# Attention inside an adaLN block: scores computed once and transposed, against scores computed twice in 32-row tiles

## The chip, the core and the metric

The kernel runs on one NeuronCore of a Trainium2 chip. TensorE (PE) multiplies matrices and writes to eight PSUM banks of 128x512 float32; VectorE (DVE), ScalarE (ACT) and GpSimd (POOL) work on elements; SyncE (SP) issues DMAs. Each engine runs its own instructions in order and waits on semaphores. The metric is the device time of one execution in microseconds (us).

## The reference, cut to what matters

There are 8 batches of 128 tokens with 128 features. For each batch:

```python
plan = sinkhorn(x, r, c)                    # 31 dependent steps, 128x128 per batch
Q, K, V = plan @ W.T + b                    # 16 heads of 8 features
attn = softmax(Q @ K.T / sqrt(8))           # 16 heads x 128 queries x 128 keys
x = x + (attn @ V) @ Wo.T + bo
h = modulated(x)                            # a 128x128 product for each batch
x = x + ffn(layernorm(h))                   # one of 8 experts per token, and a shared one
```

Everything is float32. The attention output of all batches must be there before the tokens are sorted to experts.

## The kernel before

It has four stages. First the Sinkhorn iteration. Then the projections of q, k and v for two halves of four batches. Then attention, which is what the change replaces. Last come layer norm, routing and the expert layers.

Attention runs in 32 units, one for each batch and group of four heads. A unit is `t`, and the loops on PE, VectorE, ScalarE and GpSimd are written out in the same order of `t`.

- Masking: a head has only 8 features, so q and k are masked to keep heads apart. ScalarE makes four copies of q for each half, one per group of heads (`qT_group`, line 542). VectorE and GpSimd make four copies of k (`kT_head`, lines 908 and 463).
- Scores: one float32 product with 128 contraction rows and 512 columns makes 128 queries against 4 heads x 128 keys (line 658). In the trace a float32 product is two matmul instructions ("x2").
- VectorE takes the row maxima (line 916) and subtracts them (line 923). ScalarE takes the exponential (line 554).
- PE transposes the four 128x128 tiles (line 669). ScalarE copies them out twice, as float16 and as float32 (line 319), and GpSimd makes the remainder in float16 (line 470).
- PE multiplies with v, split in three bfloat16 parts with a column of ones for the denominator: 8 short products of 27 columns (line 684).
- Once per batch, VectorE adds the parts and divides. PE transposes, applies the output weights (line 729) and the modulation (line 737). VectorE adds the residual (line 969) and takes the statistics (line 963).

The helper `due(t, lag)` says at which unit a batch's later steps come. SyncE issues loads at the start, is then idle until the tokens are stored (line 345), and issues nothing within attention.

## Time and profile before

| | us |
|---|---|
| median of 3 runs | 247.69 |
| lowest, highest | 247.25, 247.77 |
| the profiled execution | 246.65 |
| its span, first to last instruction | 244.9 |
| Sinkhorn and its preparation | about 0 to 104 |
| projections | about 104 to 113 |
| attention | about 113 to 179 |
| routing and experts | about 179 to 245 |

A row of groups gives the line, engine, operation, what it writes and reads with shapes, its count, busy time, the mean ns of one, and the idle time ahead of it with what ended it. "PEld" is the loading of stationary operands; it runs beside the matmuls. A queue row (SPq) is the time that an engine takes to issue a DMA. An engine's busy share says little by itself; what counts is which wait ends last.

### The profile page before, as it was taken

The numbers are of one execution on the slowest core, as the hardware profiler recorded it, in microseconds if no ns is written. First come the engines' busy times: TensorE is split into PE (matmuls) and PEld (weight loads), VectorE is DVE, ScalarE is ACT, GpSimd is POOL, SyncE is SP. The second block draws the span as 40 slices with busy tenths as digits, with TensorE's granted clock in tenths as the row PEclk, the third lists the DMA queues.
The fourth block names the chain that finished last, engine by engine and source line by source line (L and its number), as shares of the span: only waits on it lengthen the run. The fifth ranks groups of instructions, "written<-read, shape, count | busy, mean of one in ns | idle before, by whom it ended". The sixth has DMA issues, their size and how long they took to land.

```text
span 244.9 us, 7151 instructions
## 1 busy us (share of the span) xinstructions
PE 167.9 (69%) x2312; PEld 130.3 (53%) x2312; DVE 158.8 (65%) x553; ACT 103.6 (42%) x284; POOL 133.5 (55%) x280
## 2 busy tenths in 40 slices
PE   0116666566665666598999999994847889995700
PEld 0115555555555555474666666764535378984500
DVE  0586676666766667748999999996675955552100
ACT  4841000010000100149899999998332205563400
POOL 3263333333333333589598977666130177888884
PEclk9999999999999999999999999998555999999965
DMA  7995869200000000000000000000002044234333
GB/s 183 250 388 45 35 35 31 9 0 0 0 0 0 0 0 0 0 3 1 3 0 3 0 3 0 4 1 0 3 0 72 14 95 102 33 44 47 32 34 30
DMA packets 10526, 9.18 MB, mean 37 GB/s; under 512 B 1312, under 2 KB 10016, under 8 KB 10256
## 3 DMA queue, kind: packets, MB, share of 16 engines
q1 hardware_dynamic: 6832, 6.51, 15.2%
q0 software_dynamic: 2640, 1.98, 7.0%
q10 hardware_dynamic: 1040, 0.52, 0.8%
q8 instruction: 7, 0.11, 0.2%
q14 instruction: 7, 0.06, 0.1%
HBM read 6.97 MB, written 3.02 MB: 41 GB/s over the span
## 4 chain that ended last, share of the span: by engine, by line
PE 29%; issue 27%; POOL 23%; DVE 10%; POOLq 4%; ACT 2%; DMA 2%; SPq 1%; DVEq 0%; ACTq 0%
PE bank L658 10%; POOL out_dram L491 9%; PE bank L669 4%; POOL u_now L403 3%; POOL u_diff L407 3%; POOL u_diff L405 3%; POOL u_prev L412 2%; POOL block_rows L481 2%; PE bank L684 2%; DMA modT_sb<-modT_dram 2%; PE bank L634 2%; PE bank L708 1%; POOLq L401 1%; PE bank L773 1%; DVE shifted L923 1%
## 5 line engine op out<-in xcount | busy, mean ns | idle before, releaser
L470 POOL TENSOR_TENSOR probsT<-probsT 128x512 f16<-128x512 f32 x32 | 37.0, 1160 | 14.3 <-ACT probsT L319 14.2
L619 PE MATMUL bank<-inv,kr 128*128 128x1 bf16 (+1 forms) x744 | 24.8, 166 | 22.6 <-DVE inv L877 16.7
L525 ACT ACTIVATE moved_each<-bank 128x8 f32<-128x8 f32 x31 | 5.5, 178 | 76.1 <-PE bank L628 76.1
L619 PEld LDWEIGHTS bank<-inv,kr 128*128 128x128 bf16 x744 | 22.2, 104 | 25.2 <-DVE inv L877 19.2
L319 ACT ACTIVATE probsT<-bank 128x512 f16<-128x512 f32 x64 | 34.7, 604 | 0.0
L658 PE MATMUL bank<-kT_head,qT_group 128*128 128x512 f32 x64 | 34.0, 616 | 0.7 <-DVE shifted L923 0.7
L403 POOL TENSOR_TENSOR u_now<-r_sb,inv 128x8 f32<-128x8 f32 x31 | 7.2, 231 | 41.4 <-DVE inv L877 39.6
L491 POOL DMA_INDIRECT out_dram<-block_out,scatter_index x15 | 23.5, 1570 | 4.6 <-issue 4.6
L669 PEld LDWEIGHTS bank<-ident,probs 128*128 128x128 f32 x128 | 15.7, 141 | 18.0 <-ACT probs L554 9.1
L481 POOL DMA_INDIRECT block_rows<-token_rows_dram,gather_index x15 | 14.7, 980 | 18.3 <-DVE gather_index L1045 14.0
L619 PE MATMUL bank<-inv,kcT 128*128 128x1 bf16 (+1 forms) x744 | 24.2, 165 | 0.0
L880 DVE TENSOR_TENSOR inv<-inv 128x8 f32<-128x8 f32 x124 | 21.1, 170 | 4.3
L916 DVE TENSOR_REDUCE neg_max<-bank 128x4 f32<-128x512 f32 x32 | 21.9, 685 | 2.9 <-PE bank L658 2.7
L872 DVE TENSOR_TENSOR_SCAN sums<-bank,floor 128x32 f32<-128x32 f32 x62 | 13.8, 223 | 15.0 <-PE bank L619 15.0
L619 PEld LDWEIGHTS bank<-inv,kcT 128*128 128x128 bf16 x744 | 22.5, 104 | 0.5
L923 DVE TENSOR_TENSOR shifted<-bank,neg_max 128x512 f32<-128x512 f32 x32 | 21.9, 685 | 0.7
L554 ACT ACTIVATE probs<-shifted 128x512 f32<-128x512 f32 x32 | 20.6, 643 | 3.1 <-DVE shifted L923 3.0
L669 PE MATMUL bank<-ident,probs 128*128 128x128 f32 x128 | 19.3, 273 | 1.8 <-ACT probs L554 1.8
L628 PE MATMUL bank<-moved,ones_bf 128*128 128x8 bf16 x31 | 5.9, 189 | 16.3 <-POOL moved L411 16.3
L877 DVE RECIPROCAL inv<-sums 128x8 f32<-128x8 f32 x62 | 12.6, 204 | 2.1
L628 PEld LDWEIGHTS bank<-moved,ones_bf 128*128 128x128 bf16 x31 | 3.2, 105 | 18.9 <-POOL moved L411 18.9
L1075 DVE SCALAR_TENSOR_TENSOR hmid<-bank,block_rows,silu 128x256 f32<-128x256 f32 x15 | 7.3, 484 | 9.0 <-ACT silu L589 9.0
(191 smaller groups left out, 342.6 us busy)
## 6 DMA issues: line engine op xcount, KB each, us to landing
gu_sb<-gate_up_dram SPq DMA_DIRECT2D x1, 2304.0 KB, 10.1
down_sb<-down_dram SPq DMA_DIRECT2D x1, 1152.0 KB, 12.4
out_dram<-zero_row_dram SPq DMA_DIRECT2D x1, 960.0 KB, 37.8
token_rows_dram<-rows SPq DMA_DIRECT2D x2, 258.0 KB, 3.9
xT_sb<-xT_dram ACTq DMA_DIRECT2D x1, 512.0 KB, 5.0
x_sb<-x_dram SPq DMA_DIRECT2D x2, 256.0 KB, 4.6
out_dram<-y_sb SPq DMA_DIRECT2D x2, 256.0 KB, 2.5
block_rows<-token_rows_dram,gather_index POOLq DMA_INDIRECT x15, 3.1
```

The source lines that it names most:

```text
L319: nc.scalar.activation(copy, bank[2 + t % 2][:], ACT.Copy, scale=P_SCALE).then_inc(pt_ready, 1)
L403: g.tensor_tensor(u_now[:], r_sb[:], inv[:, 1, 0, :], ALU.mult).then_inc(u_taken, 1)
L470: g.tensor_tensor(probsT16[:, t % RING, 1], probsT[:, t % RING], probsT16[:, t % RING, 0], ALU.subtract).then_inc(split_done, 1)
L481: g.indirect_dma_start(out=block_rows[:, j, :], out_offset=None, in_=token_rows, in_offset=bass.IndirectOffsetOnAxis(gather_index[:, j:j + ...
L491: g.indirect_dma_start(out=out, out_offset=bass.IndirectOffsetOnAxis(scatter_index[:, j:j + 1], 0), in_=block_out[:, j, :], in_offset=None ...
L554: nc.scalar.activation(probs[:, t % 2], shifted[:, t % 2], ACT.Exp).then_inc(prob_done, 1)
L619: last = mm(out[:, COLS * b:COLS * b + PARTS - k], upper(matrix[:, k, b, :]), upper(inv[:, side, 0:PARTS - k, b:b + 1]).rearrange("p k b - ...
L658: mm(bank[t % 2][:], qT_group[:, q, b, :], kT_head[:, :, b, :], start=True, stop=True).then_inc(s_mm, 1)
L669: last = nc.tensor.transpose(bank[2 + t % 2][:, P * hh:P * hh + P], probs[:, t % 2, hh, :], ident[:])
L880: v.tensor_tensor(inv[:, side, k, :], inv[:, side, k - 1, :], upper(inv[:, side, k - 1, :]), ALU.subtract).then_inc(ready, 1)
L916: v.tensor_reduce(neg_max[:, t % 2], bank[t % 2][:].rearrange("p (h k) -> p h k", h=HG), AX.X, ALU.max, negate=True).then_inc(max_done, 1)
L923: v.tensor_tensor(shifted[:, t % 2], bank[t % 2][:].rearrange("p (h k) -> p h k", h=HG), neg_max[:, t % 2].unsqueeze(2).broadcast_to([P, H ...
```

## The change

Attention takes another form. All numbers of heads and batches stay.

- q and k are made once in plain layout (`qT`, `kT`). Per batch, one elementwise product masks k (`k_head`): VectorE does it for the first batch, GpSimd for the others.
- First scores (`scores`): a unit is now 32 features (4 heads), and the product has 32 contraction rows instead of 128, with 512 columns. Only its row maxima are used. A unit has one of three PSUM banks.
- The negated maxima of a batch (128 queries x 16 heads) are transposed by PE, copied by VectorE (`max_copy`) and moved by four DMAs into rows of `q_pad`.
- Second scores (`shifted_scores`): `k_pad` and `q_pad` hold each head in 32 rows: row 0, 4, 8, ... a feature, row 1 a one (in k) and the negated maximum (in q). A product of 32 contraction rows and 128 columns gives keys x queries with the maximum subtracted. There are 16 for each batch, written as 8 in each half step, alternating between two groups of rows.
- ScalarE takes the exponential out of PSUM straight to `probsT`.
- `weighted`: 16 float32 products per batch, each with 128 contraction rows, 32 stationary columns and 128 moving columns. They write to four groups of 32 partitions. v and a column of ones are in `v_pad`.
- ScalarE copies the result (`o_copy`), and eight DMAs per batch gather outputs and denominators (`oT_raw`, `den`). VectorE takes the reciprocal of 128x128 denominators and multiplies.
- The order is written in half steps `s`, two for each batch; the second scores of a batch come 5 half steps after its first (`LAG`).
- Sixteen DMAs fill `q_pad` and `k_pad` from `qT` and `kT`, and two memsets clear them at the start.

Its core, as a diff:

```diff
...
-                mm(bank[t % 2][:], qT_group[:, q, b, :], kT_head[:, :, b, :], start=True, stop=True).then_inc(s_mm, 1)
...
-                    last = nc.tensor.transpose(bank[2 + t % 2][:, P * hh:P * hh + P], probs[:, t % 2, hh, :], ident[:])
...
+                group = slice(ROWS * l, ROWS * l + ROWS)
+                mm(bank[u % S_BANKS][:], qT[group, b, :], k_head[group, b % 2], start=True, stop=True).then_inc(s_mm, 1)
...
+            def shifted_scores(units):
+                for b, i, u in units:
+                    if i == 0:
+                        pe.wait_ge(max_in[b % 2], 16 * LAYERS * (b // 2 + 1))
+                    if b == 0 and i == 0:
+                        pe.wait_ge(ones_in, 16)
+                        pe.wait_ge(v_made, 2)
+                        pe.wait_ge(q_made, 2)
+                    if u >= T_BANKS:
+                        pe.wait_ge(prob_done, u - T_BANKS + 1)
+                for l in range(LAYERS):
+                    for b, i, u in units:
+                        rows_i = slice(ROWS * i, ROWS * i + ROWS)
+                        last = mm(bank[T_BANK + u % T_BANKS][:, P * l:P * l + P], k_pad[rows_i, l, b, :],
+                                  q_pad[rows_i, l, b, :], start=True, stop=True)
+                        if l == LAYERS - 1:
+                            last.then_inc(t_mm, 1)
+
...
+            def weighted(b):
+                pe.wait_ge(prob_done, HG * (b + 1))
+                pe.wait_ge(v_padded, b + 1)
+                if b:
+                    pe.wait_ge(o_copied, b)
+                if of_batch(b - 4):
+                    pe.wait_ge(h_ready, b - 3)
+                for l in range(LAYERS):
+                    for i in range(HG):
+                        last = mm(bank[6][ROWS * i:ROWS * i + ROWS, P * l:P * l + P],
+                                  v_pad[:, b % 2, HG * l + i].rearrange("p d s -> p (d s)"),
+                                  probsT[:, (HG * b + i) % RING, l, :], start=True, stop=True)
                 last.then_inc(o_mm, 1)
...
+            def output(b):
+                pe.wait_ge(oT_ready, b + 1)
+                pe.wait_ge(max_rows_made, min(b + 5, B))
+                if b:
+                    pe.wait_ge(x2_ready, b)
+                mm(bank[7][:, 0:P], oT_sb[:, b % 2], woT_sb[:], start=True, stop=True).then_inc(y_mm, 1)
...
+            sp.wait_ge(pads_cleared, 2)
+            sp.dma_start(k_pad[MAX_ROW:P:ROWS].rearrange("p l b n -> p (l b) n"),
+                         ones[0:HG, :].unsqueeze(1).broadcast_to([HG, LAYERS * B, P])).then_inc(ones_in, 16)
+            for half in range(2):
+                bs = slice(HB * half, HB * half + HB)
+                for made, src, dst in ((q_made, qT, q_pad), (k_made, kT, k_pad)):
+                    sp.wait_ge(made, half + 1)
+                    for l in range(LAYERS):
+                        sp.dma_start(dst[0:P:STEP, l, bs, :], src[ROWS * l:ROWS * l + ROWS, bs, :]
+                                     ).then_inc(pad_in[half], 16)
+
+            for b in range(END):
+                m = b - 1
+                if of_batch(m):
+                    sp.wait_ge(max_rows_made, m + 1)
+                    if m < 2:
+                        sp.wait_ge(pad_in[0], 16 * 2 * LAYERS)
+                    if m == HB:
+                        sp.wait_ge(pad_in[1], 16 * 2 * LAYERS)
+                    for l in range(LAYERS):
+                        sp.dma_start(q_pad[MAX_ROW:P:ROWS, l, m, :], max_rows[HG * l:HG * l + HG, m % 2, :]
+                                     ).then_inc(max_in[m % 2], 16)
+                m = b - 3
+                if of_batch(m):
+                    sp.wait_ge(o_copied, m + 1)
+                    if m >= 2:
+                        sp.wait_ge(oT_ready, m - 1)
+                    for l in range(LAYERS):
+                        for row, t in ((0, oT_raw), (MAX_ROW, den)):
+                            sp.dma_start(t[ROWS * l:ROWS * l + ROWS, m % 2, :], o_pad[row:P:STEP, m % 2, l, :]
+                                         ).then_inc(o_in[m % 2], 16)
 
             sp.wait_ge(normed, B)
             sp.wait_ge(score_ready, 1)
...
+            def normalized(b):
+                dve.wait_ge(o_in[b % 2], 16 * 2 * LAYERS * (b // 2 + 1))
+                v.reciprocal(den[:, b % 2], den[:, b % 2]).then_inc(den_ready, 1)
+                dve.wait_ge(den_ready, b + 1)
+                if b >= 2:
+                    dve.wait_ge(y_mm, b - 1)
+                v.tensor_tensor(oT_sb[:, b % 2], oT_raw[:, b % 2], den[:, b % 2], ALU.mult).then_inc(oT_ready, 1)
...
+            for s in range(2 * END):
+                b, part = divmod(s, 2)
+                for unit in s_units(s):
+                    scores(*unit)
+                shifted_scores(t_units(s))
+                if s == 1:
+                    values()
+                if part == 0:
+                    if of_batch(b - 1):
+                        max_transpose(b - 1)
+                    if of_batch(b - 7):
+                        modulated(b - 7)
+                else:
+                    if of_batch(b - 5):
+                        output(b - 5)
+                    if of_batch(b - 3):
+                        weighted(b - 3)
+                if s == 2 * (B + 4):
                     norm_transposes(0)
             logits(0)
             pe.wait_ge(ffn_in, 32)
...
```

On TensorE, one unit of the loop before (a quarter of a batch): the scores, four transposes and eight products with v.

```order
L658 MATMUL bank<-kT_head,qT_group 128x512 [waits shift_done]
L669 MATMUL bank<-ident,probs 128x128 [waits pt_ready,prob_done]
L669 MATMUL bank<-ident,probs 128x128 x3
L684 MATMUL bank<-v,probsT 128x27 [waits split_done]
L684 MATMUL bank<-v,probsT 128x27 x7
```

And one batch of the change in its steady state, in the middle of the loop: `k_head,qT` are the first scores, `q_pad,k_pad` the second, `ident,neg_max` the transpose of the maxima, `kcT,v_pad` the products with v (the exponentials lie in the memory of `kcT`), `woT_sb,oT_sb` the output and `x,wmodT` the modulation.

```order
L693 MATMUL bank<-k_head,qT 128x512 [waits max_done,q_made,k_masked]
L693 MATMUL bank<-k_head,qT 128x512 [waits max_done]
L708 MATMUL bank<-q_pad,k_pad 128x128 [waits prob_done]
L708 MATMUL bank<-q_pad,k_pad 128x128 x7
L719 MATMUL bank<-ident,neg_max 128x128 [waits x2_ready,max_done]
L749 MATMUL bank<-x,wmodT 128x128 [waits o_copied,mod_ready,x2_ready]
L693 MATMUL bank<-k_head,qT 128x512 [waits max_done] x2
L708 MATMUL bank<-q_pad,k_pad 128x128 [waits prob_done,max_in_1]
L708 MATMUL bank<-q_pad,k_pad 128x128 x7
L740 MATMUL bank<-woT_sb,oT_sb 128x128 [waits x2_ready,max_rows_made,oT_ready]
L730 MATMUL bank<-kcT,v_pad 32x128 [waits o_copied,h_ready,v_padded,prob_done]
L730 MATMUL bank<-kcT,v_pad 32x128 x15
```

Four score products a batch stay, 16 transposes and 32 products of 27 columns go, and 16 products of 128 columns for the second scores and 16 for v come. The waits on the maxima and on the outputs are now waits for DMAs or for what follows one.

On SyncE before, from the last loads to the end:

```order
L336 DMA down_sb<-down_dram 128x2304
L338 DMA out_dram<-zero_row_dram 1920x128
L345 DMA token_rows_dram<-rows 128x4x129 [waits score_ready,normed]
L345 DMA token_rows_dram<-rows 128x4x129
L351 DMA out_dram<-y_sb 128x4x128 [waits base_ready] x2
L46 UNCONDITIONAL_BRANCH [waits out_done,out_filled]
```

Nothing lies between the loads and the store of the tokens. In the change, the place in the middle of the loop where one batch ends and the next begins (`max_rows` are the maxima, `o_pad` the outputs; the last two rows stand four times in turn):

```order
L375 DMA oT_raw<-o_pad 32x128
L375 DMA den<-o_pad 32x128
L366 DMA q_pad<-max_rows 4x128 [waits max_rows_made]
L366 DMA q_pad<-max_rows 4x128 x3
L375 DMA oT_raw<-o_pad 32x128 [waits oT_ready,o_copied]
L375 DMA den<-o_pad 32x128
```

Each batch has four DMAs of 4 rows for its maxima and eight of 32 rows for its outputs, twelve in one queue. The outputs belong to the batch two before that of the maxima, and the maxima of the next batch are issued behind the eight outputs.

## Rows read from the trace of the kernel before

**Rows 1.** The page: span, busy time of each engine, and granted TensorE clock in 40 slices
```profile
span 244.9 us, 7151 instructions
PE 167.9 (69%) x2312; PEld 130.3 (53%) x2312; DVE 158.8 (65%) x553; ACT 103.6 (42%) x284; POOL 133.5 (55%) x280
...
PEclk9999999999999999999999999998555999999965
```

**Rows 2.** Stages: stretch, then each engine's busy time, granted clock, DMA share, GB/s
```profile
113.00:170.00 57.00, 54.35 (x464) 35.89 (x463) 52.66 (x103) 53.85 (x111) 42.66 (x41) 1.00 0.01 1
170.00:179.00 9.00, 6.81 (x40) 5.37 (x40) 4.49 (x18) 3.89 (x9) 2.83 (x3) 0.50 0.01 2
```

**Rows 3.** The chain of waits, 108 to 118 us: start, duration, what
```profile
109.94 0.89 PE bank L644 x8
...
113.44 0.87 PE bank L658 x2
...
114.34 0.70 DVE neg_max L916
...
115.07 0.70 DVE shifted L923
```

**Rows 4.** The page, costliest groups, those of the attention loop
```profile
L470 POOL TENSOR_TENSOR probsT<-probsT 128x512 f16<-128x512 f32 x32 | 37.0, 1160 | 14.3 <-ACT probsT L319 14.2
...
L658 PE MATMUL bank<-kT_head,qT_group 128*128 128x512 f32 x64 | 34.0, 616 | 0.7 <-DVE shifted L923 0.7
...
L916 DVE TENSOR_REDUCE neg_max<-bank 128x4 f32<-128x512 f32 x32 | 21.9, 685 | 2.9 <-PE bank L658 2.7
...
L554 ACT ACTIVATE probs<-shifted 128x512 f32<-128x512 f32 x32 | 20.6, 643 | 3.1 <-DVE shifted L923 3.0
```

**Rows 5.** All instructions of line 916, row maxima: durations, first and last start
```profile
L916 DVE TENSOR_REDUCE neg_max<-bank x32: 678/683/693, 114.3 to 166.2; 128x4 f32<-128x512 f32 x32
```

**Rows 6.** Timeline of SyncE's queue: start, duration, what
```profile
3.79 0.43 SPq L333 DMA_DIRECT2D wqT_sb<-wqT_dram  x1
4.26 0.43 SPq L333 DMA_DIRECT2D wkT_sb<-wkT_dram  x1
```

**Rows 7.** DMA issues: KB each, median us from issue to landing
```profile
x_sb<-x_dram SPq DMA_DIRECT2D x2, 256.0 KB, 4.6
out_dram<-y_sb SPq DMA_DIRECT2D x2, 256.0 KB, 2.5
```

**Rows 8.** Timeline of ScalarE and VectorE, 108 to 113 us
```profile
108.30 1.14 ACT L534 ACTIVATE planT<-bank,vcol 128x128 f32<-128x128 f32 x4 [3.06 <-PE bank L634]
109.32 2.80 ACT L542 ACTIVATE qT_group<-bank,bias_q,quadrant 128x512 f32<-128x512 f32 x4
110.05 2.97 DVE L908 TENSOR_SCALAR kT_head<-bank,quad,bias_k 128x512 f32<-128x512 f32 x4 [2.31 <-PE bank L642]
```

**Rows 9.** Groups by line and shape, VectorE: two reciprocals and a product
```profile
L959 DVE RECIPROCAL inv_den<-o 128x16 f32<-128x16 f32 x8 | 1.9, 243 | 0.0
L937 DVE RECIPROCAL rstd<-rstd 128x4 f32<-128x4 f32 x2 | 0.4, 178 | 3.3 <-ACT rstd L305 3.3
L977 DVE TENSOR_TENSOR o_sb<-o,inv_den 128x128 f32<-128x128 f32 x8 | 3.7, 458 | 0.0
```

**Rows 10.** The chain of waits, 171 to 179 us, from the last output product on
```profile
175.87 0.81 PE bank L729 x2
...
178.28 0.30 DVE stats L963
```

**Rows 11.** Memsets on GpSimd, and VectorE's wait at the start
```profile
L415 POOL MEMSET v<- 128x1152 f32 x1 | 1.1, 1057 | 0.2 <-POOL u_prev L412 0.2
7.63 0.07 DVE L836 MEMSET kept<- 128x8 f32 x1 [7.63 <-DMA modT_sb<-modT_dram]
```

**Rows 12.** Two lines' matmuls: durations min/median/max, first and last start
```profile
L634 PE MATMUL bank<-diag,kr x16: 421/421/582, 104.4 to 107.8; 128*128 128x128 f32 x16
L644 PE MATMUL bank<-wvT_sb,planT x16: 272/275/275, 109.8 to 113.2; 128*128 128x128 f32 x16
```

450 lines of the change are left out of this document (207 added, 243 removed).

## The prediction

> **What bounds the kernel now.** I read the page first, then the stages, then the chain of waits. The page gives a span of 244.9 us and a TensorE busy for 69% of it [rows 1]. The stages say more: from 113 to 170 us TensorE is busy for 54.35 of 57 us, VectorE for 52.66 and ScalarE for 53.85 [rows 2]. So attention is a tight ring with TensorE in front, and every engine nearly full. The row maxima give its pace: 32 of them start between 114.3 and 166.2 us, so a unit takes 51.9 / 31 = 1.67 us and a batch 6.7 us [rows 5]. In the chain the scores of a unit take 0.87 us, in two instructions [rows 3]. From 170 to 179 us the last batches drain at a granted clock of 0.50 of 2.4 GHz, that is 1.2 GHz [rows 2]; the last statistics start at 178.28 and end at 178.6 [rows 10]. The change must beat 6.7 us per batch, or lose its longer start and end.
>
> **What goes.** The subtraction (32 x 0.685 us of VectorE), the copies and splits (37.0 us of GpSimd) and the two copies out on ScalarE go [rows 4]. VectorE keeps the row maxima (0.685 us each, 2.74 per batch), ScalarE the exponentials (0.643 each, 2.57 per batch) [rows 4]. These engines become slack: with reciprocal, products, residual and statistics VectorE has about 4.6 us per batch, ScalarE with its two copies about 3.7. The gain of the change is here, and it is only worth what TensorE and SyncE leave of it.
>
> **TensorE, per batch.** A float32 instruction of 512 columns takes 0.87 / 2 = 0.43 us, one of 128 columns 0.89 / 8 = 0.11 us [rows 3]. The number of contraction rows or of stationary columns isn't in these prices. One after another, the four first scores are 8 x 0.43 = 3.48 us, the 16 second scores 32 x 0.11 = 3.56, the 16 products with v another 3.56, and output, modulation and transpose 5 x 0.11 = 0.55. That is 11.15 us against 6.7. The change therefore pays only as far as products in different groups of 32 rows or columns run beside each other. No row of before shows such products, as all have the full 128 x 128. The bounds are no overlap (the prices above) and four at a time (a quarter). I take about half: pairs of instructions that overlap, since a product's two instructions use the same group and each group alternates with one other in the second scores. Then two first scores cost 3 slots of 0.43 instead of 4 (2.6 us per batch), eight second scores 9 slots of 0.11 (2.0 us per batch), the products with v 17 slots (1.9 us), and 0.55 stays: 7.0 us per batch.
>
> [...]
>
> **SyncE, per batch.** Its queue issues a DMA every 4.26 - 3.79 = 0.47 us [rows 6]. Twelve are 5.7 us per batch, below TensorE's 7.0. For the landing I take 2.5 us from the start of the issue, the shortest row, for stores of y; the row of 4.6 for the first loads is the other end [rows 7], and from below nothing but the issue itself, 0.43, bounds it.
>
> In the Trainium skill (DMA: Bandwidth & Descriptors, Anatomy of one DMA) a fixed cost of about 2 us stands for every DMA whatever its size, which speaks against moving 16 KB pieces on the path; with 2.0 the sum below would be about 1 us less.
>
> **The ring of waits.** Maxima of batch b must be made before TensorE starts the output and the products with v of batch b-2 (2.1 us). Then come the copy by ScalarE (0.65), eight issues, the last of which lands 3.3 + 2.5 us after the first starts, reciprocal and product (1.2), statistics (0.3), two row maxima (1.4), residual and copy of the maxima (0.5); then the maxima of b+2 are made. That is 12.0 us for two batches, 6.0 per batch, just under 7.0. The reciprocal is dearer than it looks: 243 ns for 16 columns, 178 for 4, so 5.4 ns a column, and 0.85 us for 128 [rows 9]. The product takes 0.46 us by the mean of line 977 [rows 9]; I take 0.4. While VectorE waits for the outputs its row maxima stand behind; three PSUM banks let TensorE go on for three units.
>
> **The start.** k for the first half is ready for VectorE at 110.05, and one operation of 512 columns there takes 2.97 / 4 = 0.74 us [rows 8]. With the masked product (0.69), the first scores start at 111.6 instead of 113.4 [rows 3]: 1.8 us earlier. But then four first scores, the values of both halves (1.8 us) and two more scores run on TensorE (7 us), and the maxima of batch 0 are in max_rows near 119. SyncE is free by then: ScalarE ends planT at 109.44, its q copy takes 2.80 / 4 = 0.70 us [rows 8], and 16 issues from 110.2 end at 117.8. The last of the four DMAs of the maxima starts 1.4 us later and lands 2.5 us after that, so the second scores start at 123. First scores for 2.5 batches are done by then.
>
> The memsets are hidden. GpSimd clears 1152 columns in 1.06 us [rows 11], so 4096 take 3.8 us, and VectorE waits idle until 7.63 for the small loads [rows 11]. Without this cover they would cost some 4 us.
>
> **The sum.** From 123: 5.5 batches of first scores (14.3 us), 8 of second scores (16.0), 8 of products with v (15.2), 7 of the small ones (3.9) are 49.4 us, to 172.4. Then the last batch's way out: copy 0.7, the last DMA lands 5.8 later (178.9), reciprocal and product 1.3, residual of batch 6 0.3, at 180.5. From the output product to the end of the last statistics it took 178.6 - 175.87 = 2.7 us before [rows 10]; the modulation of batch 6 now lies in between, 0.5 us. This ends at 183.7, 5.1 us later than before. Everything behind it is unchanged, so the profiled 246.65 us becomes 251.8. The median of the runs is 1.04 us above that execution: 252.9, rounded to 253.0 us, slower by 2%.
>
> **The rivals.**
>
> 1. Overlap of three or four at a time. TensorE needs about 4 to 5 us per batch and SyncE's 5.7 bound the loop. The first outputs are copied near 129; 84 issues then remain, 39.9 us, so the last lands near 171, 8 us earlier than in my sum. The end comes at about 244.9, faster by 1.1%. For it: groups of products are written in the order that alternates rows or columns. Against it: each product is two instructions in one group, and the second scores alternate between two groups only. Chance 0.20.
> 2. Stationary loads don't overlap. A second score needs two loads of 128 columns, and these can't be shorter than the 0.11 us at which load and matmul of line 644 follow each other [rows 3]. Then the second scores cost 3.56 instead of 2.0 us per batch, 12.5 us in all: 265.4. Chance 0.20.
> 3. No overlap at all. 5.5 x 3.48 + 8 x 7.12 + 3.9 = 80.0 us instead of 49.4: 283.5. Chance 0.12.
> 4. The clock falls to 1.2 GHz in the whole loop, since waits for DMAs cut TensorE's work into pieces. It did so from 170 on, with 6.81 of 9 us busy [rows 2]; and line 634, right after the many small products of the Sinkhorn loop, took 421 ns an instruction where line 644 with the same shape took 275 [rows 12]. All 49.4 us double: 302. Against it: before, the loop held 1.00 with work as dense as my forecast has. Chance 0.06.
>
> My forecast has 0.42. Its own range is 248 to 259: the landing of 4.6 instead of 2.5 us adds 4.2 at start and end, and a ring of waits above 7.0 adds more; scores that hide the second scores of the other row groups take about 4 off.
>
> **How the numbers follow.** The range of 243.5 to 284 holds the forecast and rivals 1 to 3 but for their ends; the slow clock and half of rival 3's spread lie above it. A change of 0.2%, 0.5 us, is about what can be told from none here. Faster is rival 1 nearly whole: 0.20. The same is the point where its end meets that of the forecast: 0.05. Slower: 0.75.
>
> **What would show it.** Right: first scores near 111.6, second scores near 123, 7 us between batches, TensorE busy and SyncE issuing about 80% of the loop, last statistics near 184. Rival 1: SyncE's issues without gaps at 0.47 us, TensorE waiting for them. Rival 2: loads back to back in the second scores, products with v still fast. Rival 3: 11 us per batch. Rival 4: granted clock 0.50 from 123 on. The forecast is wrong at its root if SyncE's issue of a DMA inside SBUF takes another time than 0.47 us, or if the products in 32-row groups cost less than half.

## The result: 265.5 us, and the profile after

The changed kernel takes 265.53 us (median of the runs, 264.27 to 265.84), against 247.73 for the kernel before on the same chip: a ratio of 1.071 with a 95% interval of 1.068 to 1.074. The forecast was 253.0 us. The direction was right, the loss more than three times as large as I said (17.8 us, not 5.3). The runs of some of the kernels below fall in two groups some 2 or 3% apart, the longer ones with the lower mean clock; there the shorter group is compared, and ratios and intervals are of it.

The page of the changed kernel: the span, the busy times, the granted clock in 40 slices, the chain that ended last, and the groups of the attention loop.

```profile
span 264.1 us, 7329 instructions
PE 175.1 (66%) x2440; PEld 140.3 (53%) x2440; DVE 143.9 (54%) x522; ACT 70.3 (27%) x213; POOL 102.6 (39%) x253
PEclk9999999999999999977577675865555599999985
...
issue 26%; PE 23%; POOL 22%; SPq 16%; DVE 4%; POOLq 4%; DMA 3%; ACT 1%; DVEq 0%
...
L693 PE MATMUL bank<-k_head,qT 32*128 32x512 f32 x64 | 28.6, 868 | 2.3 <-DVE neg_max L975 2.2
L708 PE MATMUL bank<-q_pad,k_pad 32*128 32x128 f32 x256 | 27.7, 378 | 3.5 <-DMA q_pad<-max_rows 3.3
...
L987 DVE RECIPROCAL den<-den 128x128 f32<-128x128 f32 x8 | 7.6, 953 | 25.9 <-DMA den<-o_pad 25.9
...
L730 PE MATMUL bank<-kcT,v_pad 128*32 128x128 f32 x256 | 13.5, 378 | 0.4 <-ACT h_sb L589 0.4
```

Against [rows 1] and [rows 2] two things stand out. The granted clock was whole until 170 us before; now it first falls near 115 us and goes back and forth until the loop is over. And VectorE has waited 25.9 us for the DMAs of the denominators, a wait that did not exist.

The same by stages. The columns are those of [rows 2]: stretch, its length, then busy time and instructions of PE, weight loads, VectorE, ScalarE and GpSimd, the granted clock, the share of the DMA engines and GB/s.

```profile
123.00:135.00 12.00, 12.00 (x105) 9.77 (x108) 5.02 (x9) 3.84 (x7) 1.73 (x4) 0.50 0.01 3
135.00:151.00 16.00, 13.23 (x164) 10.20 (x158) 8.12 (x15) 6.59 (x12) 3.27 (x5) 0.76 0.07 18
151.00:167.00 16.00, 12.56 (x149) 10.31 (x149) 8.54 (x18) 4.79 (x9) 0.83 (x2) 0.68 0.07 19
167.00:181.00 14.00, 10.46 (x133) 8.62 (x133) 2.54 (x6) 6.03 (x12) 0.42 (x1) 0.72 0.08 21
181.00:199.00 18.00, 10.21 (x68) 8.30 (x66) 9.75 (x32) 4.77 (x10) 2.12 (x1) 0.50 0.06 16
```

From 123 to 135 us TensorE has no gap, at half the clock, 1.2 GHz. From 135 to 167 it is busy for 79 to 83% of the time at a clock that changes between 0.50 and 1.00. No other engine is full.

The outputs of batch 0 are copied at 134.22, those of batches 1 to 7 between 139.19 and 185.36: 7.7 us a batch on average (before, 6.7 [rows 5]; forecast, 7.0). The last statistics end at 197.1 us, before at 178.6 [rows 10]: that is 18.5 of the 19.2 us by which the span grew, so next to nothing changed behind the loop.

One revolution of what the batches wait for, read from the timeline of the changed kernel (start, duration, engine, line, operation, what it made from what, and in brackets the idle time ahead of it with its releaser), TensorE, VectorE, ScalarE and SyncE's queue:

```profile
149.44 0.95 DVE L987 RECIPROCAL den<-den 128x128 f32<-128x128 f32 x1 [3.68 <-DMA den<-o_pad]
150.64 1.28 DVE L975 TENSOR_REDUCE neg_max<-bank 128x4 f32<-128x512 f32 x2
152.60 0.28 DVE L983 COPY max_rows<-bank 16x128 f32<-16x128 f32 x1 [0.48 <-PE bank L719]
...
154.31 0.80 PE L740 MATMUL bank<-woT_sb,oT_sb 128*128 128x128 f32 x2
155.04 1.61 PE L730 MATMUL bank<-kcT,v_pad 128*32 128x128 f32 x32
155.93 2.22 SPq L366 DMA_DIRECT2D q_pad<-max_rows  x4
156.73 0.58 ACT L582 COPY o_pad<-bank 128x512 f32<-128x512 f32 x1 [1.09 <-PE bank L730]
158.25 0.51 SPq L375 DMA_DIRECT2D oT_raw<-o_pad  x1
...
163.32 0.59 SPq L375 DMA_DIRECT2D den<-o_pad  x1
165.13 0.95 DVE L987 RECIPROCAL den<-den 128x128 f32<-128x128 f32 x1 [0.98 <-DMA den<-o_pad]
```

The reciprocal of batch 1 starts at 149.44, that of batch 3 at 165.13: 15.7 us for two batches. Between them lie, in order: reciprocal to the end of the maxima's copy 3.44; to the copy of the outputs of batch 3, 3.85; the copy 0.58; SyncE's queue, still busy with the maxima, 0.94; from the first to the eighth issue 5.07; and landing 1.81. These add up to 15.69. In the revolution between, of batches 0, 2 and 4, the queue's wait for the maxima is longer, 2.2 us (148.45 to 150.65). The four terms around the DMAs, 8.40 us, are half of it.

### The profile page after: what moved, and what is told of

It is laid out like the page before. It is cut to its first block, busy times and chain, and to the rows that moved or that the text cites. A ratio compares the mean times of both kernels' runs of the same rounds, so it can differ in the third digit from the quotient of the medians.

```text
span 264.1 us, 7329 instructions
## 1 busy us (share of the span) xinstructions
PE 175.1 (66%) x2440; PEld 140.3 (53%) x2440; DVE 143.9 (54%) x522; ACT 70.3 (27%) x213; POOL 102.6 (39%) x253
## 4 chain that ended last, share of the span: by engine, by line
issue 26%; PE 23%; POOL 22%; SPq 16%; DVE 4%; POOLq 4%; DMA 3%; ACT 1%; DVEq 0%
SPq L375 11%; POOL out_dram L511 8%; PE bank L693 4%; SPq L366 4%; PE bank L770 4%; PE bank L708 3%; POOL u_now L433 3%; POOL u_diff L437 2%; POOL u_diff L435 2%; POOL u_prev L442 2%; POOL block_rows L501 2%; PE bank L730 2%; DMA modT_sb<-modT_dram 2%; PE bank L664 1%; POOLq L431 1%
## 5 line engine op out<-in xcount | busy, mean ns | idle before, releaser
L649 PE MATMUL bank<-inv,kr 128*128 128x1 bf16 (+1 forms) x744 | 24.8, 166 | 22.8 <-DVE inv L931 16.7
L649 PEld LDWEIGHTS bank<-inv,kr 128*128 128x128 bf16 x744 | 22.2, 104 | 25.4 <-DVE inv L931 19.2
L693 PE MATMUL bank<-k_head,qT 32*128 32x512 f32 x64 | 28.6, 868 | 2.3 <-DVE neg_max L975 2.2
L708 PE MATMUL bank<-q_pad,k_pad 32*128 32x128 f32 x256 | 27.7, 378 | 3.5 <-DMA q_pad<-max_rows 3.3
L975 DVE TENSOR_REDUCE neg_max<-bank 128x4 f32<-128x512 f32 x32 | 20.6, 683 | 14.1 <-PE bank L693 14.1
L574 ACT ACTIVATE kcT<-bank 128x512 f32<-128x512 f32 x32 | 17.4, 595 | 39.4 <-PE bank L708 39.4
L708 PEld LDWEIGHTS bank<-q_pad,k_pad 32*128 32x128 f32 x256 | 23.9, 273 | 5.3 <-DMA q_pad<-max_rows 3.7
L987 DVE RECIPROCAL den<-den 128x128 f32<-128x128 f32 x8 | 7.6, 953 | 25.9 <-DMA den<-o_pad 25.9
L491 POOL COPY v_pad<-v_sb 128x128 f32<-128x128 f32 x8 | 3.3, 414 | 39.9 <-PE bank L730 38.6
L730 PE MATMUL bank<-kcT,v_pad 128*32 128x128 f32 x256 | 13.5, 378 | 0.4 <-ACT h_sb L589 0.4
L693 PEld LDWEIGHTS bank<-k_head,qT 32*128 32x128 f32 x64 | 7.9, 240 | 8.7 <-DVE neg_max L975 5.1
```

The costliest lines, as they stand in the source:

```text
L574: nc.scalar.activation(probsT[:, u % RING], bank[T_BANK + u % T_BANKS][:].rearrange("p (l q) -> p l q", l=LAYERS), ACT.Exp).then_inc(prob_ ...
L649: last = mm(out[:, COLS * b:COLS * b + PARTS - k], upper(matrix[:, k, b, :]), upper(inv[:, side, 0:PARTS - k, b:b + 1]).rearrange("p k b - ...
L693: mm(bank[u % S_BANKS][:], qT[group, b, :], k_head[group, b % 2], start=True, stop=True).then_inc(s_mm, 1)
L708: last = mm(bank[T_BANK + u % T_BANKS][:, P * l:P * l + P], k_pad[rows_i, l, b, :], q_pad[rows_i, l, b, :], start=True, stop=True)
L730: last = mm(bank[6][ROWS * i:ROWS * i + ROWS, P * l:P * l + P], v_pad[:, b % 2, HG * l + i].rearrange("p d s -> p (d s)"), probsT[:, (HG * ...
L975: v.tensor_reduce(neg_max[:, b % 2, HG * l:HG * l + HG], bank[u % S_BANKS][:].rearrange("p (i k) -> p i k", i=HG), AX.X, ALU.max, negate=T ...
```

## The experiments

Issues in SyncE's queue were the first suspect. For all DMAs of lines 366 and 375 the trace of the changed kernel has these durations (min/median/max, ns) and, for line 375, the time to landing:

```profile
L366 SPq DMA_DIRECT2D q_pad<-max_rows x32: 497/497/559, 121.3 to 173.6; - x32
...
L375 SPq DMA_DIRECT2D oT_raw<-o_pad x32: 467/592/597, 134.8 to 189.7; - x32
L375 SPq DMA_DIRECT2D den<-o_pad x32: 578/594/1753, 135.4 to 190.3; - x32
...
DMA to landing us min/median/max: 1.7/1.8/3.2
```

With the 0.04 us between them they follow at 0.55 and 0.63 us, not at the 0.47 of [rows 6]: 4 x 0.55 + 8 x 0.63 = 7.2 us a batch.

**1. The price of an issue by itself.** Seven groups of eight DMAs on SyncE ahead of the pads; everything is still computed.

```
+ sp.dma_start(scratch[:, k, :], ones[:])                    # SBUF to SBUF, 128 rows
+ sp.dma_start(scratch[0:ROWS, k, :], wqT[0:ROWS, :])        # HBM to SBUF, 32 rows
+ sp.dma_start(scratch[0:ROWS, k, :], ones[0:P:STEP, :])     # SBUF to SBUF, every fourth row
...
```

> The changed kernel, and on SyncE, idle during the Sinkhorn loop, seven groups of eight extra DMAs one behind the other, each group after the landing of the one before: (1) HBM to 128 partitions, (2) SBUF to SBUF, 128 partitions, (3) HBM to 32 partitions, (4) SBUF to SBUF, 32 adjacent partitions, (5) the same with every fourth source partition, as the outputs are gathered, (6) SBUF to SBUF, 4 adjacent partitions, (7) the same to every 32nd partition, as the maxima are placed. In the changed kernel an issue of the outputs takes 0.59 us and one of the maxima 0.50 to 0.54, against 0.43 for early loads. Theory A (the price of an issue belongs to the form of the DMA, both ends inside SBUF or rows with a stride): the dear groups show 0.59 here as well, in an idle machine, and one feature (source in SBUF, stride, number of rows) separates them. Theory B (the price comes from traffic or the other engines in the loop): all groups take 0.43 to 0.47 here. Total time as the changed kernel, 265.5 us, within 0.5, since SyncE has nothing else to do there.

The durations of the line's DMAs (min/median/max in ns, first and last start):

```profile
L363 SPq DMA_DIRECT2D scratch<-ones x40: 497/592/673, 46.2 to 80.0; - x40
L363 SPq DMA_DIRECT2D scratch<-wqT_dram x16: 347/430/11637, 16.9 to 55.8; - x16
```

Two of its groups in the timeline of SyncE's queue:

```profile
46.22 5.07 SPq L363 DMA_DIRECT2D scratch<-ones  x8
52.65 3.60 SPq L363 DMA_DIRECT2D scratch<-wqT_dram  x8
```

Eight issues from SBUF to SBUF take 5.07 us (0.63 each), eight from HBM 3.60 (0.45). In an idle queue, with 128 or 32 rows, adjacent or every fourth, an issue inside SBUF is dear. Only the last group, four rows that go to every 32nd partition, as the maxima do, has 0.50; four adjacent rows have 0.58 to 0.67. The rows that I had were of loads from HBM. The kernel took 262.69 us in its one run, 2.8 less than the 265.5 that I expected within 0.5; why is open.

**2. Four more issues a batch.**

```
+ sp.dma_start(scratch[ROWS * l:ROWS * l + ROWS, m, :], ones[0:P:STEP, :]).then_inc(probe_in, 16)   # for each l
```

> The changed kernel with four more DMAs a batch on SyncE, between those of the outputs, from a constant to a scratch tile that nobody reads: 16 issues a batch instead of 12. Theory A (SyncE's queue bounds): 32 issues of 0.63 us come on top, 20.2 us, so 284 to 287 us. Theory B (TensorE bounds): a batch has 8.0 us and 12 issues take 7.4, so only what exceeds TensorE's pace shows, and with a pace of about 8 us some 14 us or less.

283.49 us, ratio 1.147 (1.144 to 1.151): 18.0 us more than the changed kernel, for 32 issues of 0.63 = 20.2 us, and just under the 284 to 287 of theory A. Issues put between those of the outputs stand nearly whole on the path.

**3. Fewer issues on this queue.** The obvious reading of 2 is that the queue is the bound. So DMAs were moved to other queues, with nothing left out: the denominators' to ScalarE, the maxima's to GpSimd, or the maxima's to GpSimd with the fills of k_pad and the last two batches' denominators on ScalarE.

```
- for row, t in ((0, oT_raw), (MAX_ROW, den)): sp.dma_start(...)
+ for row, t in ((0, oT_raw),): sp.dma_start(...)     # and act.dma_start(den...) behind the copy of the outputs
```

> The changed kernel with the four DMAs for denominators of each batch issued by ScalarE behind its copy, instead of by SyncE: SyncE then issues 8 DMAs a batch instead of 12. Theory A (SyncE's queue bounds the loop from the first outputs on, 134.8 to 190.9 us): 32 issues of 0.63 us leave the queue, up to 20 us; TensorE and the ring of waits then bound, at about 6.0 to 7.0 us a batch against 8.0, so 8 to 14 us go: 252 to 258 us. Theory B (TensorE at its lower clock bounds the loop, SyncE's queue only fills up behind it): no more than 2 us go, 263.5 or more.

> The changed kernel with the four DMAs of the maxima issued by GpSimd instead of SyncE, nothing else. The run with three DMAs a batch gave 243.6 us, at a clock of 1.00 from 135 us on and 4.8 us a batch: TensorE is no limit near 8 us, it runs slow because it waits. So the number of issues on the path is the cause, and where they stand decides. Theory E (issues on any queue that delays nothing else are free): SyncE keeps 8 issues, 5.1 us a batch, GpSimd has the room, and the time falls by most of 8 x 2.3 us: 247 to 254 us. Theory F (leaving SyncE's queue gains nothing, as with the denominators on ScalarE, since TensorE's clock stays low): 262 us or more.

> The kernel with the maxima's DMAs on GpSimd, and two more moves to where ScalarE has nothing to do: the eight DMAs that fill k_pad, and the denominators' DMAs of the last two batches. Theory E: the last batch's eight issues take 2.5 us instead of 5.1 and the last but one's too, and SyncE is free of the fills by 116 us instead of 121: 3 to 6 us less than the kernel with only the maxima moved, so 243 to 249 us. Theory F: no difference to it beyond 1 us.

Denominators on ScalarE: 267.44 and 269.59 us (two more runs took 271.61 and 272.46), so 2 to 4 us slower. Maxima on GpSimd: 263.8, ratio 1.062 (1.058 to 1.067), 2 us less than the changed kernel where 11 to 19 were forecast. The third: 264.99, ratio 1.069 (1.066 to 1.072). In the first ScalarE's own queue now holds exponentials back. In its timeline the four issues lie between the copy and the next exponential; the profile names TensorE as the releaser of the idle time, but the issues end at 153.63 us, and the exponential starts at 153.73:

```profile
150.57 0.59 ACT L582 COPY o_pad<-bank 128x512 f32<-128x512 f32 x1 [1.57 <-PE bank L737]
151.19 2.44 ACTq L605 DMA_DIRECT2D den<-o_pad  x4
153.73 1.08 ACT L574 ACTIVATE kcT<-bank 128x512 f32<-128x512 f32 x2 [2.57 <-PE bank L715]
```

A fourth kernel, the third with one denominator's DMA of batches 2 to 5 on ScalarE too, took 264.45 to 267.32 us in three runs and 259.99 in one. So the load of the queue alone does not set the period, though it is near its limit.

**4. The granted clock.** The first scores as products over all 128 rows (q's other rows meet zeros in k_head), everything computed.

```
- mm(bank[u % S_BANKS][:], qT[group, b, :], k_head[group, b % 2], start=True, stop=True)
+ mm(bank[u % S_BANKS][:], qT[:, b, :], k_head[:, b % 2], start=True, stop=True)
```

> The changed kernel with the first scores computed with all 128 contraction rows instead of 32, with the same 512 columns and in the same order; the maxima are then not those of the heads and the result is not the reference's. Theory C (TensorE's clock falls in the ramp, from 122 to 135 us at 0.50 though TensorE is busy there all the time, since products of 32 rows count as less work): with 128 rows the granted clock stays 1.00 for most of 111 to 135 us, the first outputs are copied 2 to 4 us earlier than 134.2, and the total falls by 2 to 4 us to about 262 to 263.5, less what the lost overlap costs (first scores no longer run beside second scores: up to 0.5 us a half step, mostly hidden behind SyncE). Rival (the clock falls because TensorE had waited at 111 to 115 us, whatever the rows): the clock shows 0.50 from 122 to 135 us as before, and the time is 265.5 or more.

264.05 us, ratio 1.066 (1.064 to 1.069). The stages:

```profile
123.00:135.00 12.00, 12.00 (x105) 6.67 (x105) 6.08 (x11) 3.81 (x7) 2.36 (x3) 1.00 0.02 4
135.00:151.00 16.00, 15.27 (x162) 9.13 (x158) 8.34 (x15) 6.18 (x12) 2.63 (x4) 1.00 0.07 20
```

All maxima are those of the heads, other than I had written. TensorE is as busy from 123 to 135 as in the changed kernel, 12.00 of 12 us, and has its full clock, where the 32-row first scores had 0.50. So there the clock is low without any gap, and products over 128 rows keep it. The number of rows is not the whole rule, though. The changed kernel runs its mix of 32-row scores and products with v, busy without a gap as before, at the full clock a little later:

```profile
136.00:141.00 5.00, 5.00 (x78) 3.74 (x76) 2.67 (x5) 3.35 (x7) 1.32 (x2) 1.00 0.10 26
```

What makes the clock rise and fall among these products stays open. And the time hardly moves, 1.5 us where 2 to 4 were forecast: first scores over all rows do not run beside the second scores. A half step of both takes 3.0 us at the full clock, against 2.1 with 32 rows at half the clock and 1.2 with 32 rows at the full clock.

**5. Three DMAs a batch.** One of the four DMAs of the maxima and two of the eight of the outputs; the rest is left out, so three quarters of the maxima are not subtracted and three quarters of the outputs are constants. Once with 32-row and once with 128-row first scores.

```
- for l in range(LAYERS):
+ for l in range(1):          # in both loops of SyncE, with the waits to match
```

> The changed kernel with three DMAs a batch in the loop instead of twelve: one of the four for the maxima and two of the eight for the outputs; the rest of the maxima and outputs is left out, all waits stay. SyncE's queue then needs under 2 us a batch. The run with the denominators on ScalarE fell against the theory that SyncE's queue alone bounds. New theory D (two limits stand at the same height: SyncE's queue at 8.0 us a batch, and TensorE at its lower clock, in work and in a ring with the copies of 7 to 8 us): the period stays above 6.5 us a batch, granted clock 0.5 to 0.7, and only the shorter ways at start and end of the loop (five issues of 0.6 us fewer after the last copy) and part of the period go: 250 to 259 us. Theory A as first stated (the queue alone): TensorE takes over at its full-clock price of about 5.8 us a batch, and the time falls to 243 to 248 us.

> The kernel with three DMAs a batch, and the first scores with all 128 contraction rows (maxima, outputs and denominators are in part left out or wrong). Against the changed kernel, the one with 128 rows alone gave 1.5 us, since SyncE's queue held the loop. Theory D (two limits): with both taken away the time falls more than the sum of the two alone: clock 1.00 in the loop, period about 6.5 us a batch (first scores 3.5, second 2.0, products with v 1.6, small ones 0.55, without overlap of first and second scores, so 7.6 as upper end), and 243 to 250 us, at least 4 us below the run with three DMAs and 32 rows. Rival (the clock matters little once the queue is free, the ring of waits of 12 us for two batches holds): within 2 us of the run with three DMAs and 32 rows.

243.57 us, ratio 0.986 (0.982 to 0.990), with 32 rows; 253.17, ratio 1.023 (1.019 to 1.026), with 128. The theory of two limits, with 250 to 259 us for the first and at least 4 us less for the second, missed both. The stages of the first:

```profile
123.00:135.00 12.00, 12.00 (x120) 9.79 (x120) 5.21 (x10) 4.93 (x9) 2.29 (x3) 0.58 0.02 4
135.00:151.00 16.00, 12.76 (x231) 10.06 (x229) 13.12 (x25) 8.57 (x16) 3.18 (x5) 1.00 0.03 8
151.00:167.00 16.00, 13.50 (x243) 11.10 (x237) 8.01 (x21) 10.13 (x21) 0.83 (x2) 1.00 0.03 8
```

The copies of the outputs start from 132.22 to 166.06: 34 us for 7 batches, 4.8 us each, and the clock is whole from 135 to 167. My prices give 5.8 us a batch for the same stretch, in which only four of the batches still have first scores. So TensorE is quicker than I had it, and the overlap of the first scores is worth the 10 us between the two kernels.

**6. The order that makes the overlap.** The same products, those of one row or column group one after the other.

```
- for l in range(LAYERS):
-     for i in range(HG):      # products with v; the second scores likewise
+ for i in range(HG):
+     for l in range(LAYERS):
```

> The changed kernel with the order of the products turned: in the second scores all four of one group of rows come before those of the next, and in the products with v all four of one group of columns. The same work and result. If neighbours in different groups overlap in pairs (the prediction's term, 0.05 to 0.06 us an instruction at full clock), the products with v, 32 instructions in 1.6 us at full clock, now take near 3.5 us, as at 0.11 each, and eight second scores (16 instructions, about 0.9 to 1.8 us) grow by about half. If the hardware overlaps them whatever their order, both stay. Total: 268 to 275 us by the first, 265 to 266 by the second.

270.28 us (one run). Near the full clock the 32 instructions of the products with v take, in the timeline, in this order and then alternating (the second row is of the kernel with both edits of experiment 9):

```profile
149.11 2.46 PE L730 MATMUL bank<-kcT,v_pad 128*32 128x128 f32 x32
```

```profile
156.80 1.08 PE L740 MATMUL bank<-kcT,v_pad 128*32 128x128 f32 x32
```

By [rows 3] they would take 32 x 0.11 = 3.5 us in turn; alternating over four column groups they take 1.08, so 3.3 run at a time.

**7. Filling TensorE.** Full-array bf16 products between the 32-row ones, meant to hold the clock; maxima's DMAs on GpSimd.

```
+ mm(bank[u % S_BANKS][:], ones_bf[:], fill_bf[:], start=True, stop=True)   # ahead of each first score
+ mm(bank[T_BANK + u % T_BANKS][:], ones_bf[:], fill_bf[:], start=True, stop=True)   # ahead of second scores
```

> A version meant to be fast: the changed kernel with the DMAs of the maxima issued by GpSimd, which has 6 us a batch to spare, and with one bfloat16 product of 128 rows and 512 columns of ones ahead of each score product and each second-score unit, written to the bank that the product behind it overwrites (8 a batch, 0.22 us each at full clock). Theory D: SyncE's queue needs 5.1 us a batch, the fillers keep the clock at 1.00 for most of the loop, TensorE needs 5.8 + 1.8 us: 248 to 256 us. If the clock doesn't answer to such fillers, it shows 0.5 to 0.7, and the time is 264 or more.

328.66 us, ratio 1.322 (1.311 to 1.333), where 248 to 256 were forecast. Its stages from 135 on:

```profile
135.00:151.00 16.00, 16.00 (x42) 5.38 (x43) 3.64 (x6) 1.09 (x2) 3.65 (x6) 0.50 0.00 1
```

Busy all the time at a clock of 0.50, and 42 instructions where the changed kernel has 164. Each first score now stands alone between two fillers, 2.07 us for its two instructions and about 0.5 for the filler; the second scores still overlap among themselves, 16 instructions in 2.08 us at half the clock. And the fillers do not bring the clock back. The test was too blunt to say more.

**8. Clock and queue together, and the DMAs parted.** The account that I tried next, though experiment 5 had not borne it out, was that two limits of 8 us lie on each other, SyncE's queue and TensorE at half its clock, so that lifting one does nothing. One kernel lifts both: 128-row first scores and the maxima's DMAs on GpSimd. Two others part the DMAs: eight outputs' DMAs down to two (three quarters of the outputs are constants), and four of the maxima's down to one (three quarters of the maxima are not subtracted).

```
+ mm(bank[u % S_BANKS][:], qT[:, b, :], k_head[:, b % 2], ...)   # and the maxima's DMAs in GpSimd's loop
...
- for l in range(LAYERS):
+ for l in range(1):                                          # outputs only; or maxima only
```

> First scores as products over all 128 rows, and the DMAs of the maxima issued by GpSimd instead of SyncE. Each edit by itself moved the time by 1.5 us or less. Theory A (two limits of about 8 us a batch lie on each other: SyncE's 12 issues at 0.6, and TensorE with 32-row products at the granted clock of 0.50; each edit takes one away, both together take both): the granted clock is 1.00 from 123 to 167 us, SyncE's queue has 8 issues, 5.0 us a batch, and the period is set by the ring of waits with measured prices, (products 2.0, copy 0.7, seven issues 4.4 and the last landing 2.2, reciprocal and product 1.25, statistics 0.3, two row maxima 1.4, residual and copy 0.5) = 12.8 for two batches, 6.4 a batch: about 1.4 us a batch less than the changed kernel, 254 to 257 us. Theory B (a ring through VectorE of 8 us a batch, which neither the clock nor the queue sets): 263 to 265 us, clock 1.00 and SyncE with gaps of 3 us a batch.

> Of the eight DMAs of outputs and denominators of a batch two are issued and six are left out (three quarters of the attention's outputs are therefore constants); the four DMAs of the maxima stay. SyncE issues 6 a batch, 3.3 us. Theory A (queue first, then the clock that follows its gaps): near the kernel with three DMAs a batch, 243.6, plus a later landing of the maxima by three issues of 0.55 at the start: 245 to 248 us, clock 1.00 from 135. Theory B (the chain of the maxima sets the clock and the period): 255 to 263 us.

> Of the four DMAs of the maxima of a batch one is issued and three are left out (the scores of three quarters of the heads are then not shifted by their maxima); the eight DMAs of outputs and denominators stay. SyncE issues 9 a batch, 5.6 us. Theory A: a ring of 6.4 us a batch if the clock is granted, but VectorE's reciprocal still waits for eight issues, and the row maxima stand behind it: 252 to 258 us. If the clock stays at 0.50 whenever TensorE waits for that ring (theory C: the landing of eight outputs' DMAs is what lowers the clock, as in the three kernels that moved DMAs to other queues and stayed at 265): 260 to 265 us.

Both lifted: 264.43 us, ratio 1.069 (1.062 to 1.076), 1.1 us less than the changed kernel where 9 to 11 were forecast. Its stages show a full clock until 167 us, and its list of waits for 135 to 167 us, of which one line stands in the second fence (us in total, times, longest), shows a queue with slack:

```profile
135.00:151.00 16.00, 15.26 (x162) 9.12 (x158) 8.28 (x15) 6.18 (x12) 7.03 (x12) 1.00 0.08 21
151.00:167.00 16.00, 14.63 (x163) 9.64 (x165) 8.42 (x18) 6.52 (x13) 5.49 (x11) 1.00 0.07 17
```

```profile
SPq L365 <- ACT o_pad L580: 9.9, 4, 3.9
```

Two outputs' DMAs: 246.32 us, ratio 0.993 (0.989 to 0.998). One of the maxima's: 260.26, ratio 1.052 (1.048 to 1.056), above the 252 to 258 of the same theory. My account of two limits fell. In the kernel with both lifted the reciprocals of batches 1 and 3 still start 15.2 us apart (148.77 and 163.99), with a full clock and a queue that waits. The ring is hardly shorter, as the serial first scores take on TensorE what the clock gives: 3.99 us from the maxima's copy to the copy of the outputs, against 3.85; and the last of the eight DMAs lands 7.18 us after the first issue, against 6.88. Its rows, with the second scores that nothing runs beside:

```profile
151.93 0.28 DVE L981 COPY max_rows<-bank 16x128 f32<-16x128 f32 x1 [0.48 <-PE bank L717]
156.20 0.58 ACT L580 COPY o_pad<-bank 128x512 f32<-128x512 f32 x1 [0.38 <-PE bank L728]
...
157.97 1.16 PE L706 MATMUL bank<-q_pad,k_pad 32*128 32x128 f32 x16
163.99 0.95 DVE L985 RECIPROCAL den<-den 128x128 f32<-128x128 f32 x1 [1.84 <-DMA den<-o_pad]
```

And it is the outputs' DMAs that count: 19.2 us for six of them, 5.3 for three of the maxima's. That pointed at the ring shown above, in which eight issues and a landing stand whatever the queue does otherwise.

**9. Taking the ring apart, with everything computed.** Four of the eight issues out of it (the denominators' DMAs on GpSimd, which has nothing to do at that place); the two row maxima out of it (reciprocal and product half a step later); both; and both with two more moves of issues outside the ring.

```
+ g.dma_start(den[ROWS * l:ROWS * l + ROWS, m % 2, :], o_pad[MAX_ROW:P:STEP, m % 2, l, :])   # GpSimd, m = b - 4
...
-     if of_batch(b - 4):
-         normalized(b - 4)          # part 1 of a step
+     if of_batch(b - 5):
+         normalized(b - 5)          # part 0, behind max_copy
```

> The four DMAs of the denominators of a batch are issued by GpSimd instead of SyncE; everything is computed. Theory D (a ring over two batches: reciprocal of batch m, two row maxima, residual, copy of the maxima, products with v of m+2, their copy, eight issues of 0.63 and the landing, reciprocal of m+2; 15.7 us in the changed kernel, from 149.44 to 165.13): four issues fewer stand in it, 2.5 us a ring, 1.25 a batch over seven batches, and 2.5 us once more at the last batch: 255 to 258 us. Theory B (neither the queue nor the landing of the outputs sets the period, since the maxima's DMAs on GpSimd changed nothing, and the denominators' on ScalarE cost 5 us): 263 to 267 us.

> VectorE takes the reciprocal and the product of a batch half a step later, behind the next two row maxima and the copy of the maxima, instead of ahead of them; everything is computed. Theory D: row maxima and copy of the maxima (2.1 us and the wait between them) leave the ring, and only reciprocal, product, output product and products with v stay behind the landing: 0.7 to 1.2 us a batch less for about four batches, 261 to 263 us; at the end of the loop nothing is won. Theory B: 264 to 267 us. If the later reciprocal is itself late for the output product, slower than the changed kernel.

> Both edits: denominators' DMAs on GpSimd, and the reciprocal behind the next row maxima. Theory D: the ring is down to copy, four issues and landing (0.7 + 2.5 + 1.8), reciprocal and product (1.3), output and products with v (2.0): about 9 us for two batches with what stands between, so TensorE's own work is the bound, 4.8 us a batch at the full clock and 7.8 at half. With the clock as in the kernel with three DMAs a batch (1.00 from 135 on): 247 to 252 us. With the clock at 0.50 throughout: 260 to 265 us.

> The kernel with both edits (denominators' DMAs on GpSimd, reciprocal behind the next row maxima, 250.5 us), and two more moves of DMAs; everything is computed. First, SyncE issues the eight fills of the pads for the second half of the batches behind the maxima of batches 0 and 1, not ahead of them: in the trace these issues (116.94 to 121.99) hold the maxima of batch 0, copied at 120.37, until 122.11, so the loop should start 1.7 us earlier. Second, for the last two batches ScalarE issues one DMA of outputs and one of denominators, so that no queue has more than three: 0.6 us less at each, 1.2 in all. Theory D (the issues are a term of the sum wherever the next batch waits for them): 247 to 248.5 us, level with the kernel before. A rival: TensorE, at 0.50 of its clock while the loop starts (2.1 us per 16 second scores, 134.7 for the first copy of outputs in both kernels), sets the start, and the earlier maxima win nothing: 249.5 to 250.5 us.

Denominators on GpSimd: 249.97 us in one run at a mean granted clock of 0.907, and 254.31 to 255.19 in three at 0.889 to 0.895, so 10 to 16 us less than the changed kernel; there is no interval, and the size of this step is known to a few us only. Late reciprocal: 263.52, ratio 1.063 (1.059 to 1.067), 2.0 us less, just short of the 261 to 263 on record. Both: 250.51, ratio 1.014 (1.009 to 1.018), 15.0 us less. The kernel with both, first in its stages, then in one batch of its timeline:

```profile
123.00:135.00 12.00, 10.05 (x101) 8.10 (x101) 4.19 (x8) 3.55 (x7) 1.23 (x2) 0.57 0.02 4
135.00:151.00 16.00, 13.24 (x205) 10.68 (x201) 10.82 (x20) 7.97 (x15) 10.97 (x18) 0.90 0.10 27
151.00:167.00 16.00, 13.44 (x240) 10.96 (x234) 8.28 (x20) 9.16 (x18) 7.70 (x15) 0.99 0.10 28
```

```profile
157.95 0.59 ACT L592 COPY o_pad<-bank 128x512 f32<-128x512 f32 x1 [0.46 <-PE bank L740]
158.56 2.41 SPq L376 DMA_DIRECT2D oT_raw<-o_pad  x4
158.83 2.14 POOL L500 DMA_DIRECT2D den<-o_pad  x4 [0.36 <-ACT o_pad L592]
...
162.25 0.95 DVE L998 RECIPROCAL den<-den 128x128 f32<-128x128 f32 x1 [0.60 <-DMA oT_raw<-o_pad]
```

From the copy of the outputs to the reciprocal it takes 4.3 us, where the ring above had 8.4 (156.73 to 165.13). The copies follow at 5.3 us (138.88 to 170.68 for batches 1 to 7), and the clock stands at 0.90 and 0.99 in these stages. So that the issues behind the copy of the outputs set the pace is shown, with nothing left out: four of them moved to another queue give back 10 to 16 us, while the four of the maxima, moved off the same queue in the same way, gave 2. Not shown is the part of VectorE's order in it. The late reciprocal by itself won 2.0 us, no more than the edits of experiments 3 and 4 that I counted as nothing, and in its trace, of the longest run, the reciprocals of batches 1 and 3 start 16.7 us apart (148.99 and 165.68), not less than before; and the kernel with both is no faster than the 249.97 us of the denominators alone. Nor is it known how much of the gain came by way of the clock, which rose with it.

The last kernel, with fills of the pads moved behind the first maxima and the last batches' issues spread over three queues, gave 251.4 us, ratio 1.013 (1.010 to 1.017), where 247 to 248.5 were forecast: nothing won over 250.51. In its profiled execution, of 254.15 us, the first maxima's DMAs are issued at 121.24, 0.9 us earlier than in the kernel with both edits, yet the first copy of outputs moves only from 134.71 to 134.13: TensorE at 0.50 of its clock has 12.00 busy of 12 us from 123 to 135. I had named this as the rival.

No kernel with the whole computation was found that beats the one before; the best are 1.1% (one run) and 1.4% behind it.

## Why the prediction was wrong, by its own steps

**What holds.** What goes and what it frees: VectorE and ScalarE are slack. The first scores at 111.93 us (forecast 111.6). The memsets are hidden. The way out at the end: from the last copy of outputs (185.36) to the last statistics' end (197.12) 11.8 us, against 11.3 from 172.4 to 183.7. The reciprocal takes 0.95 (said 0.85). Behind the loop nothing changes. The start was 1.6 us off: second scores at 124.6, not 123, as the fills of the pads issue at 0.63 us, not 0.47.

**The step that failed is the ring of waits: 12.0 us in my sum, 15.7 in the trace.** I listed the right links. Two of them were mis-sized: from the copy's end to the reciprocal 7.8 us instead of 5.8 (seven issues at 0.63 instead of 0.47 and one longer one are 5.07 instead of 3.3; 0.94 us of waiting for the maxima's issues wasn't in it; the landing is 1.8, not 2.5), and between the maxima's copy and the copy of the outputs 3.85 instead of 2.1: in TensorE's order the first and second scores of half a step stand ahead of the output product, and I had left them out (1.75 us, the largest single miss). With 7.85 a batch instead of 6.0 the ring, not TensorE's 7.0, sets the pace. From 124.6 us to the last copy of the outputs it takes 60.8 us instead of 49.4: 11.4 of the 13.4 us by which the last statistics come later than forecast. The start gives 1.6, the way out the rest.

**SyncE's price** was one part of it, and the prediction had named it as what could break it. It makes 1.1 of the 3.7 us by which the ring is longer, and the start late. 0.47 us was read from rows of DMAs with one end in HBM and used for DMAs inside SBUF. The bound on it from both sides was missing.

**TensorE's term was wrong the other way.** Pairs was my middle value; four column groups give 3.3 at a time. At the full clock a half step of scores takes 1.2 us where I had 2.3, and the products with v 1.08 where I had 1.9; with the small ones as I had them that makes about 4.0 us a batch, not 7.0. Rival 1 had this right, with its 4 to 5 us, and was wrong in what would then bound the loop: 5.7 us of issues, really 7.2, and above them the ring of 7.85. The Trainium skill (TensorE: Matmul & The Clock Gate, Part 3: Packing small matmuls) gives 3.07 times for four row tiles; the 3.3 for column tiles here is near it.

**The clock** was held at 1.00, with 0.06 on a fall. It fell near 115 us, over 1 us after TensorE had waited 0.77 us, was back at 118.6, and fell to 0.50 again at 122.2, with TensorE busy without a gap; after 135 us it went back and forth. This nearly doubles TensorE's batch (2.1 us for a half step of scores that takes 1.2 at the full clock, 1.94 for products with v that take 1.08) and so lengthens the TensorE link of the ring. How much of the 17.8 us that is was not separated: the kernel that keeps the clock loses nearly as much by its serial first scores. The Trainium skill (TensorE: Matmul & The Clock Gate, HAM oscillation: how this bites in real kernels) tells of waits for DMAs between bursts of products as what lowers the clock. After 135 us the traces agree in part: the changed kernel, whose longest wait on TensorE is 2.6 us, has 0.76 and 0.68, and the one with three DMAs a batch, whose longest is 1.6, has 1.00, though in all it is idle as long. From 123 to 135 they don't: 0.50 with 12.00 of 12 us busy, so gaps are not the whole of it.

**Rivals 2 and 3.** The 265.4 us of rival 2 are within 0.2 us of the result by accident: 16 instructions of second scores with their 16 loads take 1.16 us at the full clock (157.97 us in the kernel of experiment 8), 2.3 us a batch and not 3.56, so its 12.5 us of serial second scores are not there. A forecast whose number fits is not thereby the cause. Rival 3 fell with it. The range of 243.5 to 284 held the result; my own range, 248 to 259, did not.

## What to carry to other kernels

Price a DMA from a row with the same two ends, and where it stands in a chain count every issue between the first and the landing of the last: eight small DMAs in one queue cost their eight issues in latency, even in a queue that is half empty. Write down a ring of waits with everything that stands in order ahead of each link on its engine, and compare it with the busiest engine's sum before you believe either. When two experiments that each lift a suspected limit do nothing, that may be two limits on each other or a third; lift both at once before you settle, and then cut the chain in a way that leaves the computation whole.

## What the runs showed of the hardware

- An issue on SyncE took 0.59 us when both ends were in SBUF (0.50 for four rows that go to every 32nd partition), 0.43 with one in HBM; on GpSimd 0.536, on ScalarE 2.44 for four. The outputs' and denominators' DMAs landed 1.7 to 1.8 us (median) after the start of the issue, from SyncE and from GpSimd.
- Products of 32 columns alternating between four groups ran 3.3 at a time; group after group, 1.4 at a time (2.46 us instead of 3.5). Products over 32 rows alternating between two groups ran 1.5 at a time (16 in 1.16 us).
- TensorE, busy without a gap, was granted 1.00 with 128-row and 0.50 with 32-row first scores (123 to 135 us in both). With 32-row scores, as busy, it also had 1.00 from 136 to 141 us.
- First scores over 128 rows, or full-array fillers between 32-row ones, took away the overlap of first and second scores: a half step of 3.0 us instead of 1.2 at the full clock, and 42 instructions in 16 us with fillers, at 0.50.
